# Twelve experts' weights through four staging places, and the last block moved into the expert block

**Profile.** The page is one execution under the profiler, slowest core; times in us unless marked ns, Lnnn a source line. Parts: engine busy times, 40 slices in busy tenths (PEclk is TensorE's granted clock), DMA queues, the critical chain, the costliest instruction groups (busy, mean ns, idle before and its releaser), DMA issues. The chain is left out here.

```text
span 590.1 us, 15623 instructions
## 1 busy us (share of the span) xinstructions
PE 430.8 (73%) x4814; PEld 356.3 (60%) x4814; DVE 422.8 (72%) x1100; ACT 318.5 (54%) x571; POOL 329.2 (56%) x322
## 2 busy tenths in 40 slices
PE   5787507447438576569089999999999999992770
PEld 1277506446415254337069999899999999992450
DVE  3679987477795486474458888888888888882377
ACT  3474446665343785543156666766666676670110
POOL 5532211777774777766016667667667668876000
PEclk9797856668568799789689999999999999997695
DMA  8940201221212534478335444554343443110797
GB/s 220 276 111 1 82 10 41 87 90 53 83 54 68 160 110 142 133 167 118 85 64 96 95 86 99 97 93 88 82 85 80 84 88 66 47 37 0 280 360 215
DMA packets 115709, 62.44 MB, mean 106 GB/s; under 512 B 67635, under 2 KB 108817, under 8 KB 114608
## 3 DMA queue, kind: packets, MB, share of 16 engines
q1 hardware_dynamic: 106736, 44.51, 31.6%
q0 software_dynamic: 8896, 16.94, 9.8%
HBM read 24.54 MB, written 24.28 MB: 83 GB/s over the span
## 5 line engine op out<-in xcount | busy, mean ns | idle before, releaser
L1416 POOL DMA_INDIRECT expert_out<-dens,ct x150 | 169.4, 1129 | 95.3 <-issue 64.1
L537 POOL DMA_INDIRECT sorted_rows<-rows,slot x128 | 129.0, 1008 | 69.6 <-issue 47.8
L1359 ACT ACTIVATE xn<-p_nd,vcol 128x256 f32<-128x256 f32 x150 | 69.7, 465 | 55.0 <-PE p_nd L1307 55.0
L1398 DVE SCALAR_TENSOR_TENSOR ex<-p_ga,vup,xn 128x256 f32<-128x256 f32 x150 | 72.1, 481 | 21.5 <-ACT xn L1359 14.0
L1323 PE MATMUL p_cy<-region,rows 128*128 x450 | 86.0, 220 | 0.0
L1324 PE MATMUL p_cy<-region,rows 128*128 x450 | 85.7, 219 | 0.0
L1322 PE MATMUL p_cy<-region,rows 128*128 x450 | 84.2, 220 | 1.9 <-DVE dens L1377 1.9
L1387 DVE SCALAR_TENSOR_TENSOR rows<-ex,rows 128x768 f16<-128x768 f32 x75 | 71.8, 958 | 18.5 <-ACT rows L1349 15.5
L1349 ACT ACTIVATE rows<-ex 128x768 f16<-128x768 f32 x75 | 63.2, 843 | 5.1 <-DVE ex L1398 1.5
L1159 PE MATMUL p_xT<-identh,rows 128*128 128x128 f16 x128 | 14.4, 281 | 62.3 <-DVE rows L872 57.4
L1159 PEld LDWEIGHTS p_xT<-identh,rows 128*128 128x128 f16 x128 | 11.2, 128 | 68.0 <-DVE rows L872 60.5
(11 more groups left out here) (257 smaller groups left out, 1273.7 us busy)
## 6 DMA issues: line engine op xcount, KB each, us to landing
region<-expert_out SPq DMA_DIRECT2D x8, 1024.0 KB, 12.9
wst<-in_L_ffn_We_dram SPq DMA_DIRECT2D x12, 384.0 KB, 3.9
ct<-in_ctx_dram SPq DMA_DIRECT2D x8, 512.0 KB, 6.1
acc<-in_x_dram SPq DMA_DIRECT2D x8, 512.0 KB, 7.4
rows<-rows SPq DMA_DIRECT2D x8, 512.0 KB
out_dram<-acc SPq DMA_DIRECT2D x8, 512.0 KB, 3.2
expert_out<-dens,ct POOLq DMA_INDIRECT x150
wst<-in_L_ffn_We_dram SPq DMA_DIRECT2D x12, 192.0 KB, 4.5
```

The costliest lines, as they stand in the source:

```text
L537: pool.indirect_dma_start(out=sorted_d, out_offset=bass.IndirectOffsetOnAxis(ap=slot[:, k, j, m:m + 1], axis=0), in_=rows[:, k, j, m, :], ...
L1359: nc.scalar.activation(tgl[:, k, :], p_tg[k][:, 0:S], ACT.Gelu, scale=DOWN, bias=vcol[:, bass.ds(e * (2 * KR) + KR + k, 1)]).then_inc(tgl_ ...
L1398: nc.vector.scalar_tensor_tensor(thid[:, c % R, k, :], p_ta[k][:, 0:S], vup[:, bass.ds(e * (2 * KR) + k, 1)], tgl[:, k, :], ALU.add, ALU.m ...
L1416: pool.indirect_dma_start(out=y_d, out_offset=bass.IndirectOffsetOnAxis(ap=tmeta[:, c, h, 1:2].bitcast(U32), axis=0), in_=tyo[:, c % R, h, ...
```

**Old kernel.**

| | before |
|---|---|
| time, median of 3 runs | 591.91 us (590.33 to 592.28) |
| profiled execution: its own time, its span | 591.86 us, 590.1 us |
| TensorE matmul busy | 430.8 us (73%) |
| VectorE busy | 422.8 us (72%) |
| ScalarE busy | 318.5 us (54%) |
| GpSimd busy | 329.2 us (56%) |
| granted TensorE clock, mean | 0.86 |

**Reference program.**

```python
x = x + xattn(layernorm(x), ctx, ctx, w, u)          # two-way RWKV sums along 64 tokens, 128 sequences
def ffn(x, Ws1, bs1, Ws2, bs2, We1, be1, We2, be2, Wr, br):      # 8192 tokens of 128
    ys = geglu(xf @ Ws1 + bs1) @ Ws2 + bs2           # shared FFN, hidden 256
    logits = (xf @ Wr + br) / 1.5                    # 12 experts
    top_val, top_idx = top_k(logits, 2)
    top_w = softmax(top_val)
    h = einsum('nd,edh->enh', xf, We1) + be1         # expert hidden 384
    yE = einsum('enh,ehd->end', geglu(h), We2) + be2
    return ys + einsum('end,ne->nd', yE, w)          # w: the two weights of a token
x = x + ffn(layernorm(x), ...)
```

**Patch.** Two more staging places lie in a part of `region` that is free once the attention's sums are done. Each of the groups 4 to 7 now loads and converts three experts, and no conversion stands behind the FFNs. The shared FFN of group 5 leaves the first block, so that groups 5, 6 and 7 are late. The third block is gone: its instructions stand in the second, behind the tiles of each engine; the queue of loads waits for the scatters of the results itself. Of the eight `total`s, four now stand between the late FFNs instead of two. `down` of the shared FFN is renamed `downs`.

```diff
@@ -138,6 +138,8 @@
         mix = region[:, 0:C * T_LEN].rearrange("p (c t) -> p c t", t=T_LEN)
         ek = region[:, C * T_LEN:].rearrange("p (v t c) -> p v t c", v=2, t=TH)
         wexp = region[:, 0:E * KW].bitcast(F16).rearrange("p (l n) -> p l n", l=2)
+        stage = [wst[:, 0, :], wst[:, 1, :], region[:, E * KW:(E + 1) * KW], region[:, (E + 1) * KW:(E + 2) * KW]]
+        assert (E + 2) * KW <= 2 * TH * C + C * T_LEN
...
@@ -214,7 +216,7 @@
...
-        w_ld = [sem(f"w_ld{k}") for k in range(2)]
+        w_ld = [sem(f"w_ld{k}") for k in range(4)]
...
@@ -276,7 +278,7 @@
...
-            return tuple(range(2 * (g - HALF), 2 * (g - HALF) + 2))
+            return tuple(range(3 * (g - HALF), 3 * (g - HALF) + 3))
...
@@ -284,9 +286,9 @@
...
-            return {4: (0,), 5: (1,), 6: (2,), 7: (3, 4, 5)}[g]
-
-        LATE = (6, 7)
+            return {4: (0,), 5: (1,), 6: (2,), 7: (3, 4)}[g]
+
+        LATE = (5, 6, 7)
...
@@ -407,11 +409,13 @@
...
                 def weights(e):
 
-                    if e >= 2:
-                        sp.wait_ge(wlo_done, e - 1)
-                    sp.dma_start(wst[:, e % 2, 0:2 * HR], We1[e, :, :]).then_inc(w_ld[e % 2], 16)
-                    sp.dma_start(wst[:, e % 2, 2 * HR:KW].rearrange("p (k d) -> p k d", k=KR),
-                                 We2[e, :, :].rearrange("(k p) d -> p k d", p=P)).then_inc(w_ld[e % 2], 16)
+                    if e in (2, 3):
+                        sp.wait_ge(sum_nd, 2 * HB)
+                    elif e >= 4:
+                        sp.wait_ge(wlo_done, e - 3)
+                    sp.dma_start(stage[e % 4][:, 0:2 * HR], We1[e, :, :]).then_inc(w_ld[e % 4], 16)
+                    sp.dma_start(stage[e % 4][:, 2 * HR:KW].rearrange("p (k d) -> p k d", k=KR),
+                                 We2[e, :, :].rearrange("(k p) d -> p k d", p=P)).then_inc(w_ld[e % 4], 16)
...
@@ -422,12 +426,14 @@
...
                 weights(0)
                 weights(1)
                 for g in range(NG):
-                    if g > HALF:
+                    if g == HALF:
+                        weights(2)
+                        weights(3)
+                    elif g > HALF:
                         for e in experts(g):
-                            weights(e)
+                            if e + 1 < E:
+                                weights(e + 1)
                     second(g)
-                for e in experts(NG):
-                    weights(e)
 
...
@@ -436,8 +442,6 @@
...
-                for e in experts(NG + 1):
-                    weights(e)
...
@@ -644,11 +648,11 @@
...
-                        act.wait_ge(w_ld[e % 2], 32 * (e // 2 + 1))
+                        act.wait_ge(w_ld[e % 4], 32 * (e // 4 + 1))
 
                         if e == 0:
                             act.wait_ge(sum_nd, 2 * HB)
-                        nc.scalar.activation(wexp[:, 0, e * KW:(e + 1) * KW], wst[:, e % 2, :], ACT.Copy,
+                        nc.scalar.activation(wexp[:, 0, e * KW:(e + 1) * KW], stage[e % 4], ACT.Copy,
                                              scale=UP).then_inc(whi_done, 1)
...
@@ -731,8 +735,6 @@
...
-                weights(experts(NG))
-                weights(experts(NG + 1))
...
@@ -945,7 +947,7 @@
...
-                        nc.vector.scalar_tensor_tensor(wexp[:, 1, e * KW:(e + 1) * KW], wst[:, e % 2, :], UP,
+                        nc.vector.scalar_tensor_tensor(wexp[:, 1, e * KW:(e + 1) * KW], stage[e % 4], UP,
                                                        wexp[:, 0, e * KW:(e + 1) * KW],
                                                        ALU.mult, ALU.subtract).then_inc(wlo_done, 1)
...
@@ -1288,6 +1288,15 @@
...
                 tiles(mybir.EngineType.SP, tileR, 0, PADROW, body)
+                for k in range(W):
+
+                    sp.wait_ge(t_out[k], 32 * (NT // W))
+                for g in range(NG):
+                    sp.dma_start(ybuf[:, g, :], yg_d[g, :, :]).then_inc(y_in[g], 16)
+                for g in range(NG):
+                    sp.wait_ge(sum_done, g + 1)
+                    sp.dma_start(og_d[g, :, :, :], acc[:, g * J:(g + 1) * J, :]).then_inc(out_done, 16)
+                sp.wait_ge(out_done, 16 * NG)
 
             @block.tensor
             def _(pe):
@@ -1337,6 +1346,14 @@
                         down(i, c, e)
                 tiles(PE, tileE, 0, E - 1, body)
 
+                pe.wait_ge(thid_done, KR * NT)
+                pe.wait_ge(ty_done, NT)
+                for n in LATE:
+                    ups(pe, n, 0)
+                    ups(pe, n, 1)
+                    downs(pe, n, 0)
+                    downs(pe, n, 1)
+
             @block.scalar
             def _(act):
                 def high(i, c):
@@ -1363,6 +1380,10 @@
                     if last and c == W - 1:
                         high(i, c)
                 tiles(mybir.EngineType.Activation, tileE, 0, E - 1, body)
+                for n in LATE:
+                    for h in range(2):
+                        for f in range(KS):
+                            gelu(act, n, h, f)
 
             @block.vector
             def _(dve):
@@ -1407,6 +1428,28 @@
                         outy(i, c - 1, first)
                         outy(i, c, first)
                 tiles(mybir.EngineType.DVE, tileE, 0, E - 1, body)
+
+                def total(g):
+                    at = acc[:, g * J:(g + 1) * J, :]
+                    y = ybuf[:, g, :].rearrange("p (j k c) -> p j k c", j=J, k=2)
+                    dve.wait_ge(y_in[g], 16)
+                    if g in LATE:
+                        dve.wait_ge(acc_done, 2 * g + 2)
+                    nc.vector.tensor_tensor(at, at, y[:, :, 0, :], ALU.add).then_inc(add1, 1)
+                    dve.wait_ge(add1, g + 1)
+                    nc.vector.tensor_tensor(at, at, y[:, :, 1, :], ALU.add).then_inc(sum_done, 1)
+
+                due = {(6, 0): 0, (6, 1): 1, (7, 0): 2, (7, 1): 3}
+                for n in LATE:
+                    for h in range(2):
+                        for f in range(KS):
+                            geglu(dve, n, h, f)
+                        if (n, h) in due:
+                            total(due[n, h])
+                    for h in range(2):
+                        addffn(dve, n, h)
+                for g in range(len(due), NG):
+                    total(g)
 
             @block.gpsimd
...
@@ -1427,54 +1470,6 @@
...
-        with nc.Block() as block:
-            @block.sync
-            def _(sp):
-                for g in range(NG):
-                    sp.dma_start(ybuf[:, g, :], yg_d[g, :, :]).then_inc(y_in[g], 16)
-                for g in range(NG):
-                    sp.wait_ge(sum_done, g + 1)
-                    sp.dma_start(og_d[g, :, :, :], acc[:, g * J:(g + 1) * J, :]).then_inc(out_done, 16)
-                sp.wait_ge(out_done, 16 * NG)
-
-            @block.tensor
-            def _(pe):
-                for n in LATE:
-                    ups(pe, n, 0)
-                    ups(pe, n, 1)
-                    down(pe, n, 0)
-                    down(pe, n, 1)
-
-            @block.scalar
-            def _(act):
-                for n in LATE:
-                    for h in range(2):
-                        for f in range(KS):
-                            gelu(act, n, h, f)
-
-            @block.vector
-            def _(dve):
-                def total(g):
-                    at = acc[:, g * J:(g + 1) * J, :]
-                    y = ybuf[:, g, :].rearrange("p (j k c) -> p j k c", j=J, k=2)
-                    dve.wait_ge(y_in[g], 16)
-                    if g in LATE:
-                        dve.wait_ge(acc_done, 2 * g + 2)
-                    nc.vector.tensor_tensor(at, at, y[:, :, 0, :], ALU.add).then_inc(add1, 1)
-                    dve.wait_ge(add1, g + 1)
-                    nc.vector.tensor_tensor(at, at, y[:, :, 1, :], ALU.add).then_inc(sum_done, 1)
-                for n in LATE:
-                    for h in range(2):
-                        for f in range(KS):
-                            geglu(dve, n, h, f)
-                        if h:
-                            total(n - LATE[0])
-                    for h in range(2):
-                        addffn(dve, n, h)
-                for g in range(len(LATE), NG):
-                    total(g)
-
```

More of the change, by code:

```diff
@@ L340, in upa, with downs @@
             up((p_a, p_num)[f], 0, g, h, f).then_inc(upa_done, 1)
-        def down(pe, g, h):
+        def downs(pe, g, h):
             pe.wait_ge(hid_done, 4 * g + 2 * h + 2)
@@ L1248, in _ @@
                     router(g)
-                    down(pe, this, 0)
+                    downs(pe, this, 0)
                     prefix(g)
-                    down(pe, this, 1)
+                    downs(pe, this, 1)
                     if g == NG - 1:
```

**Effect.** Change in run time: -3.1%.

The kernel after takes 573.19 us (median of 4 runs, 571.02 to 574.68), beside 591.84 us for the kernel before on the same chip: a ratio of 0.9686, 95% interval 0.9646 to 0.9727. A second set of runs of it gave 573.03 us and 0.9690 (0.9668 to 0.9713). Busy times hardly moved: TensorE 433.3 us after 430.8, VectorE 422.4 after 422.8, GpSimd 331.0 after 329.2. The profiled execution took 574.68 us, with a span of 572.8 us; it is the slowest of the four.

What follows compares the result with a forecast made beforehand. The prediction took both ends of the tile stage to set the end: conversions and group 5's FFN before the tiles, TensorE's 12.3 us standstill behind them. Gains of 10.5 and 8 us sum to 18.5, giving 573.4 us, between 568 and 580.

Steps and rivals of the forecast that it cites:

- Ahead of the tiles: Before the expert tiles: without conversions and group 5's FFN behind the last scatter, the first tile load comes 10.5 us earlier, net.
- some 12 us earlier: Start of the expert tiles: how much earlier with only the last scatter remaining, allowing it 2 us to land.
- The term that was off: Group 4: one more conversion (1.16 us on ScalarE, 1.36 on VectorE) may push the later scatters by 1.3 us.
- Behind the tiles: After the last tile: three late FFNs start at once, four sums follow instead of six; 8.4 us less, counted as 8.
- The rival: All groups' scatters 10 us late in total, tail 10 us dearer as sums wait for loads: 593.4 us; slower given 0.03.

**Why the prediction was right, and where a term was off.**

The forecast was 573.4 us, from 10.5 us gained ahead of the expert tiles and 8 us behind them. 573.19 us were measured, 18.65 us less than the 591.84 before. The main cause is that the two ends of the tile stage, both on the path to the end, were made shorter: VectorE's conversions no longer hold back the first tile load, and TensorE no longer stands 12.3 us between the last tile and the late FFNs. The trace divides the gain much as forecast: the first tile load comes 9.6 us earlier (283.62 us after 293.19), and from it to the end it is 289.2 us instead of 296.9, 7.7 us less. That the total is met within 0.2 us is partly luck: ahead of the tiles 0.9 us less was gained than forecast and behind them 0.9 us more, the tile stage between them took 1.2 us longer, and the profiled execution is 1.5 us slower than the median.

**Ahead of the tiles.** The forecast said that four weight conversions and the FFN of group 5 stood behind GpSimd's last token scatter, and that with them gone the scatter alone would end the block. The trace after shows this: VectorE ends at 276.7 us, the last scatter is issued until 280.6, and the first load starts 3.04 us later. The forecast allowed 2 us for the landing, and its "some 12 us earlier" leaves 3.6 us between the last scatter and the first load in all; how the 3.04 us divide into landing and meeting of the engines is not shown. The Trainium skill, "Perfetto Trace Analysis", section "DMA Instruction — SWDGE (GPSIMD)", says that the profile ends such an instruction when its descriptors are written and not when the data have moved; the trace agrees, with these 3.04 us, and with 1.2 us in the tail where nothing but the scatter is waited for.

**The term that was off.** The forecast let one more conversion in group 4 push the later scatters by 1.3 us. In the profile of the kernel after the last scatter came 2.95 us later (it is issued until 280.58 us, before until 277.63), and in a second profile of it 2.8 us. In three more profiles of kernels with three experts per group it came 1.4, 1.2 and 0.5 us later. Counted from group 4's first scatter, which leaves out what was late before the conversions, it is 2.7 us in both profiles of the kernel after and 1.3 to 1.6 us in the other three, and 0.6 us in a kernel that has no third conversion (only the last block moved). So the term was up to 1.4 us too small in the kernel it was made for, and near in its relatives. The conversion acts through a chain of engines: it delays the rows of group 5 on ScalarE (1.15 us), the slots of that group were ready at 215.1 us, before at 212.6, and GpSimd stood idle 3.58 us ahead of group 5's first scatter, before 1.33. From there on GpSimd's scatters follow each other with few waits (0.8 and 1.2 us in group 7, before one of 1.9). The two profiles with 2.7 us also have two slow single scatters in group 7 (2.0 and 1.3 us, where most take 0.96); the other three have one of 1.3 to 1.5 us and at most one of 1.2. With two experts in group 4 and four in group 5, group 5's scatters started 2.3 us earlier, measured from the first scatter of group 4, and the kernel took 570.35 us. So the change gives back about 2.8 us by spreading the experts evenly. The forecast took the delay of one instruction, where a whole chain through three engines is delayed.

**Behind the tiles.** The forecast started the late FFNs at once behind the last tile matmul, instead of 12.3 us later, took 9.8 us for each of three, and let four sums of 2.4 us follow, not six. Measured: TensorE pauses 0.56 us, VectorE's hidden tiles of one FFN follow those of the last by 9.6 and 9.7 us, the last accumulation ends 30.8 us behind the last tile matmul (31.3 forecast), and four sums take 9.65 us. The tail, from the end of the last tile matmul to the end of the span, is 44.05 us, after 52.95: 8.9 us less, 8 forecast. The tile stage itself, from its first matmul to its last, took 242.2 us after 240.95, which the forecast had left out; it does not come from the change, as a second profile of the kernel after had 240.9 us, and over the eight profiles of this study it was 240.5 to 243.0. That second profile has a tail of 45.7 us, 7.2 us less than before, so the 8 us lie between the two.

**What each part is worth.** With the last block moved but the old staging, the kernel took 583.45 us: 7.7 us less than the 591.2 timed beside it. With the new staging added and the FFN of group 5 left where it was, 576.5 us: 7.0 us more. With that FFN made late, 573.2 us: 3.3 us more. They are not independent: with all else changed but the last block kept behind a meeting of all engines, the kernel took 585.4 us, so moving it was worth 12.2 us there. The late FFN of group 5 fills the time in which the last expert outputs land and are loaded; with that FFN back in the first block VectorE waited 6.2 us for the first of these loads. The new staging alone was not run, so its 7.0 us hold only behind the moved block. Two expectations of mine fell on this: that moving the last block alone would give 13 us (it gave 7.7), and that the FFN of group 5 could stand in either place at the same price. With the sums between the two late FFNs set later, TensorE stood 3.6 us behind that wait instead of 6.2, and the kernel took 575.7 us instead of 576.5, which is inside the noise.

**Clock.** Before, TensorE's first late matmuls ran at 1.2 GHz behind 12.3 us without work (0.63 us each for 128x512, 0.76 in the mean of 10 us), and from the first matmul of that FFN to the first of the next it was 12.2 us; after, with a granted clock of 1.00 throughout, it was 9.6 and 9.7 us. The Trainium skill, "TensorE: Matmul & The Clock Gate", section "What's actually happening", calls the throttled state the default one, which activity lifts; the trace before agrees, as its matmuls come down to 0.38 us within that FFN. So of the tail's 8.9 us about 2.6 are the clock's, an estimate from these distances. They are not certain: a second profile of the kernel after had the lower clock for its first late matmuls (0.59 us) behind the same pause of 0.56 us, 11.2 us between the first matmuls of its first two late FFNs, and a tail of 45.7 us instead of 44.05. What decides between the two was not tested.

**The rival.** That every group's scatters would be late by 2.5 us and the sums between the FFNs would stop TensorE (593.4 us) did not happen in the change as it was made: only group 5's scatters were held up by the conversions (GpSimd stood idle 3.58 us ahead of them, and 0.31 and 0.77 us ahead of those of groups 6 and 7), and the first sum at 542.48 us found its data there. With the FFN of group 5 back in the first block the second half of it did happen: VectorE waited 6.16 us for the first load and TensorE 6.18 us behind it; but the tail, with one FFN less in it, was 43.0 us, and the kernel took 576.5.

**Open.** The first tile load came at 283.6 and 283.5 us in two profiles of the kernel after and at 282.1 in one of a kernel with the same first block. In the first two, single scatters of group 7 took 2.0 and 1.3 us. Whether most runs look like the third, I can't tell. The late FFN of group 5 saves 3.3 us in the medians and 1.8 us between the two profiles; this is not explained.

**What to carry to other kernels.**

What follows rests on this one kernel. Where two stages meet, ask of each end which engine finishes last and whether its work has to stand there; work that nothing waits for belongs where the others drain, and a block boundary that forbids this costs what it keeps apart, not just its own time. The pieces of such a change depend on each other: independent work that is moved behind a stage is free only once the boundary is gone, and removing the boundary pays in full only when there is enough independent work to fill the wait. When work is spread "evenly" over a pipeline, put it in the iterations that have slack: the one iteration in which the next stage already waits passes its delay on to all behind it.

**What the runs showed of the hardware.**

The meeting of all engines between two blocks is not one price. What was measured holds the landing of the last scatter and, where there is one, the meeting. Behind the tiles, from the end of issue of the last scatter to the first load of the expert outputs, it was 6.93 us in both kernels that have the meeting there, and 1.2 to 2.95 us in those that only wait for the scatters. Ahead of the tiles, with the same wait for scatters and a meeting, it was 3.04 or 3.05 us in the four profiles with the FFN of group 5 late; where VectorE came last, the first load stood 1.03 to 1.05 us behind VectorE's end. What makes the later meeting some 4 us dearer was not tested.

The Trainium skill, "DMA: Bandwidth & Descriptors", section "Anatomy of one DMA — SWDGE (gpsimd) path", gives about 2 us of fixed cost for such a DMA. In the kernel after, the load that waits for the last scatter starts 2.2 us behind the start of its issue, which agrees; with only the last block moved it was 3.9 us, and with the sums set later 3.5.
